# A delta-rule attention and feed-forward kernel: the per-chunk transfers merged, their DRAM layouts changed, and every engine's order rewritten

## The chip, the cores and the metric

The kernel runs on one core of a Trainium2 chip. The metric is device time in microseconds of one execution. Three executions of the kernel before took 555.11, 556.52 and 561.5 us; the median is 556.52 us.

## The reference

x has shape (4, 1024, 256), float32: 4 sequences (B), 1024 tokens (L), 256 channels (D), 4 heads of 64 channels (H). Cut to what matters:

```python
x = x + layernorm(attn(layernorm(x)))
x = x + layernorm(ffn(layernorm(x)))

# attn(h)
q, k, v = (silu(conv4(h @ W.T)) for W in (Wq, Wk, Wv))       # 4 taps, causal
beta = sigmoid(h @ Wb.T)
delta = delta_rule(l2norm(q), l2norm(k), v, beta)            # S += k^T u, in chunks; (I + strict_lower(beta k k^T))^-1
local = [fir(v, f) for f in (fir_s, fir_m, fir_l)]           # 3, 15 and 63 taps, causal
p = softmax((h @ gate_w + b) / temp) * (1 - 5 eps) + eps
o = p0*local_s + p1*local_m + p2*local_l + p3*delta + p4*v
return rmsnorm(o) * norm_w @ Wo.T

# ffn(x): token shift
xr, xk = mu * x + (1 - mu) * x_prev
return sigmoid(xr @ W_r.T) * (relu(xk @ W_k.T) ** 2 @ W_v.T)
```

## The kernel before

Everything is float32. The work is cut along the tokens into N = 16 chunks of C = 64. A "unit" is one head of one sequence; the 16 units of a chunk lie as U = 8 columns of blocks on the two halves of the 128 partitions.

There are three stages. In the **first** (functions named a_...), rows of x are loaded, normalised and transposed, v is projected and convolved, and its result is kept in SBUF for the filters (vwin) and stored to DRAM (v_scratch, by v_store). The transposed normalised rows are stored too (xnT_scratch). In the **filter stage** 64 fir_tile products with Toeplitz matrices (toep_in loads them) form the long filters. The **scan** follows, and overlaps it: for each chunk n, window_in loads the normalised rows, proj makes q and k, tap, conv, silu finish them, gram makes k k^T and k q^T, and gram_store writes k k^T to DRAM (gram_scratch). It is read back three ways: its diagonal (diag_in), for the norms; its four 16x16 diagonal blocks (block_in), into G_blk, one block a partition; and, for products_in, the parts right of them (G_low: 16 wide, four pieces, and G_off: 32 wide, two pieces).

The triangular inverse is made for four chunks at a time (a "group", GROUP = 4): blocks_scaled (L1153, DVE) scales G_blk, solve_begin and 15 solve_column steps (POOL, L568 to L587) solve the 16x16 blocks, solved_store writes them to DRAM (solved_scratch), and solved_in reads them for each chunk. low_first, low_second, off_first and off_second (PE, L1610 to L1642) widen the 16x16 inverses to 32 and 64 with G_low and G_off. scan_kq, scan_u and scan_so then advance the state S; the output goes through o_..., y_rows, residual, x_..., and the feed-forward part (ffn_...), and rows_out stores it. values_in and direct_in load v for a chunk, rows_in loads x.

All ordinary transfers are issued by the sync engine, whose queue is SPq, in one fixed order. Each engine's order is written out by hand at the end of its block as a list of pieces such as proj(8, 0, 1); an engine runs its list in order, and the semaphore waits inside a piece hold back everything behind it. In the list of SPq a chunk takes 28 transfers: window_in 2, gram_store 2, block_in 4, diag_in 2, products_in 6, solved_in 4, values_in 2, direct_in 2, rows_in 2, rows_out 2.

At the start PE's first transposes (a_xT, L1431) need the identity matrix in the constants (consts_load, L285) and DVE's first normalised rows (a_first, L1033). a_first stands behind gates_prepared on DVE, which waits for temperature() on ACT (L686); temperature() stands behind toep_clear_late() (L681).

Of the kernel before, what the change touches and what calls it, by code (L numbers as in the profile page):

```python
# [11 lines left out]
P = 128  # L12
B, L, D, H = 4, 1024, 256, 4
DK = D // H
C = 64
# [43 lines left out]
def build(nc, x, out, wgate, consts, smalls, wq, wk, wv, wo, wr, wfk, wfv, fl, fms):  # L59
    ctx = ExitStack()  # L60
    with ctx:
# [7 lines left out]
        v_dram = nc.dram_tensor("v_scratch", (N, C, PAIRS, B, P), F32, kind="Internal").ap()  # L69
# [72 lines left out]
        G_blk, Y_flat, prod = carve(seq, rest_, HALF, QTR), carve(seq, rest_, 2 * QTR * (HALF + 1)), carve(seq, rest_, 2 * QTR * QTR // 4)  # L142
# [9 lines left out]
        for i in range(RING):  # L152
            whole, at = (cva.rearrange("p a t -> p (a t)"), [0]) if i == 0 else (arena, low) if i == 1 else (seq, rest_) if i < 5 else (arena, high)
            atT.append(carve(whole, at, U, C))
# [7 lines left out]
        Y_tok, W_u, G_off, Q_off = take(2 * U, C), take(2 * U, C), take(2 * U, HALF), take(U, HALF)  # L162
        G_low, Q_low = carve(seq, rest_, 2 * U, HALF), sb("q_low", [P, U, HALF])
        beta_T = G_low[:, 0:2 * PAIRS * 2].rearrange("p u k -> p (u k)").rearrange("p (a k) -> p a k", k=P)
# [3 lines left out]
        G_low4 = G_low.rearrange("p (s u) k -> p s u k", s=2)  # L168
        G_off4 = G_off.rearrange("p (s u) k -> p s u k", s=2)
# [39 lines left out]
        x4 = x.rearrange("b (n t) c -> b n t c", t=C)  # L209
        out4 = out.rearrange("b (n t) c -> b n t c", t=C)  # L210
# [63 lines left out]
        def _(sp):  # L274
# [36 lines left out]

            v_dst = v_dram.rearrange("(n two) t r b k -> two t r b n k", two=2)

# [4 lines left out]
            def v_store(b):  # L318
                sp.wait_ge(s["a_vb"], b * 8 + 8)
                for pr in range(PAIRS):  # L320
                    for par in range(2):
                        sp.dma_start(v_dst[par][:, pr, b], vb2[b % 2][HH[par], :, pr, :]).then_inc(
                            s["vb_odd_stored" if b % 2 else "vb_even_stored"], 16)

            def window_in(m):
# [9 lines left out]
                for hf in range(HALVES):  # L335
                    sp.dma_start(xwin4[:, m % 2, hf], xnT_dram[:, hf, :, C * m:C * m + C + PAD]).then_inc(
                        s["window_odd_in" if m % 2 else "window_even_in"], 16)

            def values_in(n):
                if n == 0:  # L340
                    sp.wait_ge(s["fir_mm"], TILES)
                sp.wait_ge(s["vp"], n)
                for hh in range(2):
                    sp.dma_start(v_c[HH[hh]], v_dram[n][:, :, :, HH[hh]].rearrange("t r b d -> t (r b) d")).then_inc(s["v_in"], 16)

            def direct_in(n):
# [4 lines left out]
                for hh in range(2):  # L351
                    sp.dma_start(v_o[HH[1 - hh]], v_dram[n][:, :, :, HH[hh]].rearrange("t r b d -> t (r b) d")).then_inc(s["v_o_in"], 16)

            def rows_in(n):
# [4 lines left out]
                for bb in range(2):  # L359
                    sp.dma_start(x_in[HH[bb]], x4[bb::2, n].rearrange("j t c -> t j c")).then_inc(s["x_in"], 16)  # L360

            def rows_out(n):
                sp.wait_ge(s["y_out"], n + 1)
                for bb in range(2):
                    sp.dma_start(out4[bb::2, n].rearrange("j t c -> t j c"), y_out[HH[bb]]).then_inc(s["stored"], 16)

            def gram_store(m):
# [3 lines left out]
                for hh in range(2):  # L371
                    rows = bass.AP(g_dram.tensor, g_dram.offset + (m * P + hh) * U * C, [[2 * U * C, C], [1, U * C]])
                    sp.dma_start(rows, G_tok4[HH[hh], m % 2].rearrange("p u k -> p (u k)")).then_inc(
                        s["g_odd_stored" if m % 2 else "g_even_stored"], 16)

            def block_in(m):

                g, i = divmod(m, GROUP)
                sp.wait_ge(s["g_odd_stored" if m % 2 else "g_even_stored"], 32 * (m // 2 + 1))
                sp.wait_ge(s["solved"], g)  # L380
                for half in range(2):
                    for e in range(2):
                        at_, row = 32 * i + 16 * half, HALF * half + QTR * e
                        src = bass.AP(g_dram.tensor, g_dram.offset + m * P * U * C + row * 2 * U * C + row,
                                      [[C, 2 * U], [2 * U * C, QTR], [1, QTR]])
                        sp.dma_start(G_blk[at_:at_ + 2 * U, QTR * e:QTR * e + QTR], src).then_inc(s["g_blk_in"], 16)  # L386
# [5 lines left out]
            def diag_in(n):  # L392
                sp.wait_ge(s["g_odd_stored" if n % 2 else "g_even_stored"], 32 * (n // 2 + 1))
# [7 lines left out]
            def products_in(n):  # L401

                landed = s["low_odd_in" if n % 2 else "low_even_in"]
                sp.wait_ge(s["g_odd_stored" if n % 2 else "g_even_stored"], 32 * (n // 2 + 1))
                if n < 2:
                    sp.wait_ge(s["state_zero"], 5)
# [3 lines left out]
                for hh in range(2):  # L410
                    rows = slice(C * hh, C * hh + HALF)
                    src = bass.AP(g_dram.tensor, g_dram.offset + n * P * U * C + hh * U * C + HALF,
                                  [[2 * U * C, HALF], [C, U], [1, HALF]])
                    sp.dma_start(G_off4[rows, n % 2], src).then_inc(landed, 16)
# [1510 lines left out]
```

## Time and profile before

| | us |
|---|---|
| median of three executions | 556.52 |
| the profiled execution | 555.37 |
| its span, first to last instruction | 553.4 |
| PE busy | 493.1 |
| VectorE (DVE) busy | 386.7 |
| ScalarE (ACT) busy | 338.0 |
| GpSimd (POOL) busy | 330.3 |

The mean granted TensorE clock was 0.973 of full. The device time of an execution holds about 2 us beside the span. The share of busy time is an average over stages with different limits. An engine's busy time does not count the issuing of transfers, so SPq has no row there; its issues are read from the order of time and from the rows of a tensor.

### The profile page before, as it was taken

The page shows a single profiled execution, that of the slowest core. Times are in us where ns is not written, and L with a number is a line of the kernel's source. Part 1 is how long each engine was busy: PE and PEld are TensorE (multiplying, and loading weights), DVE is VectorE, ACT ScalarE, POOL GpSimd, SP SyncE. Part 2 cuts the span into 40 slices and gives each one's busy share as a digit, 9 for nine tenths or more (in the row PEclk, how much of TensorE's full clock was granted, in tenths as well). Part 3 has the DMA queues.
Part 4 walks back from the last instruction along what each step waited for, and adds up shares of the span by engine and source line. Part 5 has one row for each costly group of instructions (what it writes and reads, how often), then busy time and mean ns, then how long its engine had stood idle before and what let it go on. Part 6 is the DMA issues. An engine that isn't in the chain of part 4 may idle for free.

```text
span 553.4 us, 23792 instructions
## 1 busy us (share of the span) xinstructions
PE 493.1 (89%) x9588; PEld 393.6 (71%) x9588; DVE 386.7 (70%) x1001; ACT 338.0 (61%) x965; POOL 330.3 (60%) x411
## 2 busy tenths in 40 slices
PE   0799969999999889789899999999979899999974
PEld 0677747667777667677787878887757778878763
DVE  4599994558678874773768788779663567666564
ACT  4499993114443664364666776585763577587762
POOL 6788404873335880485665379755567876756853
PEclk9999988999999999997999999999997899999998
DMA  8984445999443463454544453543443144343011
GB/s 278 233 262 135 153 154 138 227 221 190 86 72 78 79 144 49 87 91 73 121 83 89 90 109 67 128 72 61 84 102 58 32 119 98 83 95 80 23 39 38
DMA packets 155740, 61.11 MB, mean 110 GB/s; under 512 B 125040, under 2 KB 147440, under 8 KB 155632
## 3 DMA queue, kind: packets, MB, share of 16 engines
q1 hardware_dynamic: 155632, 59.61, 48.4%
q8 instruction: 76, 1.25, 0.9%
q14 instruction: 32, 0.26, 0.2%
HBM read 40.62 MB, written 18.95 MB: 108 GB/s over the span
## 4 chain that ended last, share of the span: by engine, by line
PE 34%; issue 18%; SPq 15%; POOL 15%; DVE 10%; DMA 3%; ACT 3%; POOLq 0%; DVEq 0%; ACTq 0%
PE bank L1497 9%; PE bank L1558 6%; POOL arena L543 3%; PE bank L1701 3%; PE bank L1442 2%; SPq L436 2%; SPq L386 2%; PE bank L1594 2%; DVE cva L1045 2%; PE bank L1506 2%; SPq L419 2%; PE bank L1738 2%; POOL arena L605 2%; SPq L398 1%; PE bank L1454 1%
## 5 line engine op out<-in xcount | busy, mean ns | idle before, releaser
L1125 DVE SCALAR_TENSOR_TENSOR arena<-bank,small,arena 128x256 f32<-128x256 f32 x192 | 91.2, 481 | 11.8 <-ACT arena L765 7.1
L516 POOL TENSOR_TENSOR seq<-seq 128x256 f32<-128x256 f32 x32 | 23.3, 728 | 64.0 <-DVE seq L1106 56.8
L1106 DVE TENSOR_TENSOR seq<-bank,seq 128x384 f32<-128x384 f32 x64 | 34.7, 555 | 25.9 <-PE bank L1497 21.9
L1497 PE MATMUL bank<-arena 128*64 128x192 f32 x512 | 50.8, 334 | 0.1
L765 ACT ACTIVATE arena<-bank,small 128x256 f32<-128x256 f32 x64 | 29.7, 471 | 29.2 <-PE bank L1558 29.0
L543 POOL TENSOR_TENSOR arena<-seq,powers 128x16 f32<-128x16 f32 x16 | 46.5, 2908 | 0.1
L1497 PEld LDWEIGHTS bank<-arena 128*64 128x64 f32 x512 | 33.3, 136 | 10.3 <-issue 4.1
L1558 PE MATMUL bank<-arena,w_k 128*128 128x268 f32 x128 | 37.0, 419 | 3.8 <-DMA arena<-xnT_scratch 2.5
L625 POOL TENSOR_TENSOR arena<-arena,neg_half 128x8 f32<-128x8 f32 x15 | 25.1, 1671 | 23.0 <-DVE arena L1213 22.9
L1558 PE MATMUL bank<-arena,w_q 128*128 128x268 f32 x128 | 35.8, 403 | 0.0
L1738 PE MATMUL bank<-seq,w_fk 128*128 128x256 f32 x120 | 32.1, 414 | 1.2 <-DVE seq L1265 1.0
L841 ACT ACTIVATE arena<-arena 128x64 f32<-128x64 f32 x128 | 32.2, 336 | 1.6 <-DMA arena<-v_scratch 1.1
L1701 PE MATMUL bank<-w_o,arena 128*128 128x256 f32 x120 | 31.3, 406 | 0.0
L1558 PEld LDWEIGHTS bank<-arena,w_k 128*128 128x128 f32 x128 | 23.3, 198 | 10.2 <-issue 3.5
L759 ACT ACTIVATE fir<-bank 128x512 f32<-128x512 f32 x16 | 9.5, 596 | 32.7 <-PE bank L1506 32.7
L1701 PE MATMUL bank<-w_r,seq 128*128 128x256 f32 x120 | 29.4, 388 | 0.0
L1701 PE MATMUL bank<-w_fv,seq 128*128 128x256 f32 x120 | 29.2, 386 | 0.0
L587 POOL TENSOR_TENSOR seq<-seq 128x30 f32<-128x30 f32 (+7 forms) x60 | 26.2, 436 | 4.7
L1738 PEld LDWEIGHTS bank<-seq,w_fk 128*128 128x128 f32 x120 | 23.4, 203 | 5.4 <-DVE seq L1265 1.8
L1265 DVE SCALAR_TENSOR_TENSOR seq<-seq,small,arena 128x256 f32<-128x256 f32 x60 | 26.7, 498 | 0.3
L1454 PE MATMUL bank<-cst,seq 128*128 128x128 f32 x128 | 20.8, 299 | 6.4 <-ACT fir L723 5.6
L1558 PEld LDWEIGHTS bank<-arena,w_q 128*128 128x128 f32 x128 | 22.3, 191 | 4.9 <-issue 1.5
(231 smaller groups left out, 1432.7 us busy)
## 6 DMA issues: line engine op xcount, KB each, us to landing
arena<-v_scratch SPq DMA_DIRECT2D x64, 128.0 KB, 3.2
arena<-fl SPq DMA_DIRECT2D x32, 192.0 KB, 4.8
arena<-fms SPq DMA_DIRECT2D x32, 192.0 KB, 5.9
arena<-xnT_scratch SPq DMA_DIRECT2D x32, 134.0 KB, 2.9
gram_scratch<-arena SPq DMA_DIRECT2D x32, 128.0 KB, 2.5
arena<-x SPq DMA_DIRECT2D x32, 128.0 KB
out<-arena SPq DMA_DIRECT2D x30, 128.0 KB
xnT_scratch<-seq SPq DMA_DIRECT2D x2, 1027.0 KB, 8.3
```

The source lines that it names most:

```text
L543: pool.tensor_tensor(rk, ssel[:, slot_of(n)], powers[:, :, :], ALU.pow).then_inc(s["norms"], 1)
L587: last = pool.tensor_tensor(into, into, part, ALU.add)
L765: act.activation(cv[:, t], proj_bank(m, t)[:, 0:B * (C + PAD)].rearrange("p (b t) -> p b t", b=B)[:, :, PAD:], ACT.Copy, scale=conv_w[:, 1 ...
L841: last = act.activation(vp[:, u, :], v_c[:, u, :], ACT.Copy, scale=rk[:, 0, u:u + 1])
L1106: nc.vector.tensor_tensor(fprod[:, q % (2 * FPAIRS), :], bank[fir_bank(q)][:, 0:2 * ROW], fgate[:, q // (TILES // 2), :], ALU.mult).then_i ...
L1125: nc.vector.scalar_tensor_tensor(cv[:, t], ps[:, :, j:j + C], conv_w[:, 1 - t // 2, t % 2, j:j + 1], cv[:, t], ALU.mult, ALU.add).then_inc ...
L1265: nc.vector.scalar_tensor_tensor(dst[:, hf].rearrange("p (b t) -> p b t", b=B), dx[:, hf].rearrange("p (b t) -> p b t", b=B), mu[:, i, hf: ...
L1454: last = nc.tensor.transpose(bank[4 + pr][:, P * k:P * k + P], vT[:, pr, at_:at_ + P], ident)
L1497: last = mm(out_[HH[i], 1 - hh], vwin[:, P * pr + 64 * hh + d, :], toep[:, g % NB, :, :, cin, :], start=True, stop=True)
L1558: last = mm(proj_bank(m, 2 * kind + g)[:, 0:B * (C + PAD)], w["kq"[kind]][:, kh, P * g:P * g + P], xwin4[:, m % 2, kh], start=(kh == 0), s ...
L1701: last = mm(dst[:, 256 * j:256 * j + 256], lhs[:, kh, P * j:P * j + P], wt[:, kh, :], start=(kh == 0), stop=(kh == 1))
L1738: last = mm(k_bank(n)[:, 256 * oh:256 * oh + 256], w["fk"][:, kh, P * oh:P * oh + P], xk[:, kh, :], start=(kh == 0), stop=(kh == 1))
```

## The change

The host gives a second copy of x, x_rows, in which the rows of a chunk lie as the SBUF tile wants them, and it undoes the same layout on the output. v_scratch is laid out so that a chunk's values are whole rows of 2 KB. G_low and G_off are replaced by one tile, G_all, which takes the whole gram of a chunk. G_blk takes 32x32 blocks of the gram in place of two 16x16 ones. What was loaded or stored by half of the partitions goes in one transfer over all of them. By the lines below, a chunk takes 16 transfers: window_in 1, gram_store 1, block_in 2, diag_in 2, products_in 1, solved_in 4, values_in 1, direct_in 2, rows_in 1, rows_out 1. G_blk moves from seq to arena, atT of slot 1 from arena to seq, and the memset of G_low goes. Semaphore counts follow. The lists of pieces of all five engines are new.

```diff
-        v_dram = nc.dram_tensor("v_scratch", (N, C, PAIRS, B, P), F32, kind="Internal").ap()
+        v_dram = nc.dram_tensor("v_scratch", (N // 2, 2, 2, C, U * DK), F32, kind="Internal").ap()
...
-        G_blk, Y_flat, prod = carve(seq, rest_, HALF, QTR), ...
+        G_flat, Y_flat, prod = carve(arena, low, 2 * QTR * (HALF + 1)), ...
+        G_blk = G_flat[:, 0:HALF * HALF].rearrange("p (i c) -> p i c", c=HALF)
...
             def v_store(b):
                 for pr in range(PAIRS):
-                    for par in range(2):
-                        sp.dma_start(v_dst[par][:, pr, b], vb2[b % 2][HH[par], :, pr, :]).then_inc(
+                    for hh in range(2):
+                        dst = bass.AP(v_dram.tensor, v_dram.offset + hh * P * row + (pr * B + b) * DK, [[row, P], [2 * P * row, N // 2], [1, DK]])
+                        sp.dma_start(dst, vb2[b % 2][:, :, pr, HH[hh]]).then_inc(
...
             def window_in(m):
-                for hf in range(HALVES):
-                    sp.dma_start(xwin4[:, m % 2, hf], xnT_dram[:, hf, :, C * m:C * m + C + PAD])...
+                sp.dma_start(xwin4[:, m % 2].rearrange("p h b t -> p (h b) t"),
+                             xnT_dram.rearrange("p h b l -> p (h b) l")[:, :, C * m:C * m + C + PAD])...
...
             def values_in(n):
-                for hh in range(2):
-                    sp.dma_start(v_c[HH[hh]], v_dram[n][:, :, :, HH[hh]].rearrange("t r b d -> t (r b) d"))...
+                src = bass.AP(v_dram.tensor, v_dram.offset + (n // 2 * 2 * P + n % 2 * C) * row, [[P * row, 2], [row, C], [1, row]])
+                sp.dma_start(v_c.rearrange("p u d -> p (u d)"), src).then_inc(s["v_in"], 16)
...
             def rows_in(n):
-                for bb in range(2):
-                    sp.dma_start(x_in[HH[bb]], x4[bb::2, n].rearrange("j t c -> t j c")).then_inc(s["x_in"], 16)
+                sp.dma_start(x_in, x_rows[n]).then_inc(s["x_in"], 16)
...
             def rows_out(n):
-                for bb in range(2):
-                    sp.dma_start(out4[bb::2, n].rearrange("j t c -> t j c"), y_out[HH[bb]]).then_inc(s["stored"], 16)
+                sp.dma_start(out[n], y_out).then_inc(s["stored"], 16)
...
             def gram_store(m):
-                for hh in range(2):
-                    rows = bass.AP(g_dram.tensor, g_dram.offset + (m * P + hh) * U * C, [[2 * U * C, C], [1, U * C]])
-                    sp.dma_start(rows, G_tok4[HH[hh], m % 2].rearrange("p u k -> p (u k)"))...
+                rows = bass.AP(g_dram.tensor, g_dram.offset + m * P * U * C, [[U * C, 2], [2 * U * C, C], [1, U * C]])
+                sp.dma_start(rows, G_tok4[:, m % 2].rearrange("p u k -> p (u k)"))...
...
             def block_in(m):
                 for half in range(2):
-                    for e in range(2):
-                        at_, row = 32 * i + 16 * half, HALF * half + QTR * e
...
-                                      [[C, 2 * U], [2 * U * C, QTR], [1, QTR]])
-                        sp.dma_start(G_blk[at_:at_ + 2 * U, QTR * e:QTR * e + QTR], src).then_inc(s["g_blk_in"], 16)
+                    at_, row = 32 * i + 16 * half, HALF * half
...
+                                  [[C, 2 * U], [2 * U * C, HALF], [1, HALF]])
+                    sp.dma_start(G_blk[at_:at_ + 2 * U], src).then_inc(s["g_blk_in"], 16)
...
             def products_in(n):
-                for hh in range(2):
...
-                    sp.dma_start(G_off4[rows, n % 2], src).then_inc(landed, 16)
-                    for half in range(2):
...
-                        sp.dma_start(G_low4[rows, n % 2, :, QTR:HALF], src).then_inc(landed, 16)
+                src = bass.AP(g_dram.tensor, g_dram.offset + n * P * U * C, [[U * C, 2], [2 * U * C, C], [1, U * C]])
+                sp.dma_start(G_all4[:, n % 2].rearrange("p u k -> p (u k)"), src).then_inc(landed, 16)
...
             def rows_out_half(j):
-                for bb in range(2):
-                    sp.dma_start(out4[2 * j + bb, N - 1], y_out[HH[bb], j]).then_inc(s["stored"], 16)
+                sp.dma_start(out[N - 1, :, j], y_out[:, j]).then_inc(s["stored"], 16)
...
-            rows_of(0, 0); small_load(); rows_of(0, 1); rows_of(1, 0); rows_of(1, 1); wv_load(); weight_load(0); wgate_load(); weight_load(1)
-            weight_load(2); weight_load(3); weight_load(4); consts_load(); weight_load(5); ...
+            rows_of(0, 0); small_load(); consts_load(); rows_of(0, 1); weight_load(0); wv_load(); weight_load(1); rows_of(1, 0); rows_of(1, 1)
+            weight_load(2); wgate_load(); weight_load(3); weight_load(4); ...
...
-            gram_store(6); solved_in(1); block_in(5); block_in(6); diag_in(5); diag_in(4); gram_store(7); solved_in(2); block_in(7); direct_in(1)
-            window_in(9); solved_in(3); products_in(2); diag_in(6); window_in(10); diag_in(7); rows_in(1); values_in(2); direct_in(2); products_in(3)
+            solved_in(1); values_in(2); block_in(5); diag_in(5); products_in(2); diag_in(4); gram_store(6); gram_store(7); direct_in(1); block_in(6)
+            block_in(7); solved_in(2); window_in(10); diag_in(6); solved_in(3); products_in(3); direct_in(2); rows_in(1); window_in(11); diag_in(7)
...
             def scan_zero():
-                pool.memset(G_low, 0.0).then_inc(s["state_zero"], 1)
...
             def blocks_scaled(g):
-                by_row = d2_blk.rearrange("p a (i o) -> p (a i) o", o=1).broadcast_to((P, HALF, QTR))
+                by_row = d2_blk.rearrange("p a (i o) -> p (a i) o", o=1).broadcast_to((P, HALF, HALF))
                 nc.vector.scalar_tensor_tensor(G_blk, G_blk, -1.0, by_row, ALU.mult, ALU.mult).then_inc(s["g_scaled"], 1)
...
-            toep_clear_late(); temperature(); a_xT_out(0, 0); ...
+            temperature(); toep_clear_late(); a_xT_out(0, 0); ...
...
-            gram_out(5, 0); fir_block(15); values(0); silu(6, 1); ...
+            fir_block(14); values(0); tap(5, 1); ... tap(7, 0); fir_block(15); ...
...
-            fir_product(8); wo_centred(); fir_product(9)
+            gates_mixed(); wo_centred(); fir_product(0); fir_product(1)
...
             def low_first(n):
-                        last = mm(bank[3][rows, QTR * u:QTR * u + QTR], G_low4[upper, n % 2, u], ...
+                        last = mm(bank[3][rows, QTR * u:QTR * u + QTR], G_all4[upper, n % 2, u, HALF * half:HALF * half + HALF], ...
...
             def off_first(n):
-                        last = mm(bank[3][low, HALF * u:HALF * u + HALF], G_off4[top, n % 2, u], Y_tok4[top, n % 2, u, 0:HALF],
+                        last = mm(bank[3][low, HALF * u:HALF * u + HALF], G_all4[top, n % 2, u, HALF:C], Y_tok4[top, n % 2, u, 0:HALF],
```

## Rows read from the trace of the kernel before

**Rows 1.** Page, part 1: engine, busy us (share of the span), instructions.

```profile
PE 493.1 (89%) x9588; PEld 393.6 (71%) x9588; DVE 386.7 (70%) x1001; ACT 338.0 (61%) x965; POOL 330.3 (60%) x411
```

**Rows 2.** Stretches: length, busy us of each engine (instructions), granted clock, DMA share, GB/s.

```profile
0.00:20.00 20.00, 3.44 (x12) 2.79 (x13) 7.55 (x34) 7.89 (x5) 14.41 (x20) 1.00 0.94 267
...
205.10:249.60 44.50, 37.46 (x1155) 30.16 (x1149) 29.18 (x66) 21.56 (x63) 19.43 (x25) 0.96 0.45 73
...
249.60:260.00 10.40, 9.63 (x243) 7.82 (x244) 3.10 (x8) 4.99 (x18) 4.76 (x11) 0.67 0.50 89
...
387.60:411.10 23.50, 20.37 (x553) 17.06 (x552) 14.10 (x32) 16.40 (x56) 12.95 (x10) 1.00 0.43 86
...
411.10:450.00 38.90, 33.63 (x902) 28.09 (x903) 21.60 (x54) 20.87 (x63) 30.06 (x49) 0.87 0.38 82
...
450.00:505.00 55.00, 53.16 (x1447) 44.09 (x1446) 37.52 (x97) 40.88 (x134) 38.03 (x36) 1.00 0.35 76
```

**Rows 3.** SPq's waits, 180 to 250 us: us in total, times, longest.

```profile
SPq L436 <- DMA solved_scratch<-seq: 0.5, 1, 0.5
```

**Rows 4.** Issues of gram_scratch: ns of one, min/median/max; first and last start.

```profile
L386 SPq DMA_DIRECT2D seq<-gram_scratch x64: 308/449/1932, 145.4 to 409.2; - x64
...
L373 SPq DMA_DIRECT2D gram_scratch<-arena x32: 452/594/1570, 141.0 to 405.5; - x32
```

**Rows 5.** SPq in order of time: start, us, line, transfer, count.

```profile
205.11 2.51 SPq L436 DMA_DIRECT2D arena<-solved_scratch  x4
...
248.20 0.92 SPq L419 DMA_DIRECT2D seq<-gram_scratch  x2
...
387.69 1.12 SPq L373 DMA_DIRECT2D gram_scratch<-arena  x2
...
407.90 1.78 SPq L386 DMA_DIRECT2D seq<-gram_scratch  x4
```

**Rows 6.** The chain that ended last, in order of time: start, us, what.

```profile
200.66 4.43 DMA solved_scratch<-seq
...
248.69 1.63 DMA seq<-gram_scratch
...
409.24 1.83 DMA seq<-gram_scratch
```

**Rows 7.** All engines in order of time, start of the span.

```profile
2.02 5.32 ACT L681 ACTIVATE arena<-powers 128x6144 f32<-128x6144 f32 x1
...
7.25 0.19 ACT L686 ACTIVATE small<-small 128x1 f32<-128x1 f32 x1
...
9.10 0.67 SPq L285 DMA_DIRECT2D cst<-consts  x1
...
12.01 1.37 DVE L1033 TENSOR_SCALAR seq<-seq,mv_a,rs_a 128x256 f32<-128x256 f32 x4
...
15.78 1.12 PE L1431 MATMUL bank<-cst,seq 128*128 128x128 f32 x4 [15.78 <-DMA cst<-consts]
```

**Rows 8.** DMA issues: transfer, count, KB each, median us from issue to landing.

```profile
arena<-v_scratch SPq DMA_DIRECT2D x64, 128.0 KB, 3.2
...
gram_scratch<-arena SPq DMA_DIRECT2D x32, 128.0 KB, 2.5
...
v_scratch<-seq SPq DMA_DIRECT2D x8, 256.0 KB, 4.2
...
small<-smalls SPq DMA_DIRECT2D x1, 16.5 KB, 3.6
```

**Rows 9.** SPq, ACT and PE in order of time.

```profile
87.21 3.59 SPq L322 DMA_DIRECT2D v_scratch<-fir  x4
...
94.67 0.60 ACT L759 ACTIVATE fir<-bank 128x512 f32<-128x512 f32 x1 [6.32 <-PE bank L1506]
...
209.90 0.73 PE L1610 MATMUL bank<-arena,seq 16*32 16x16 f32 x64
```

**Rows 10.** Groups of instructions: busy us, mean ns of one, idle before.

```profile
L1165 DVE SCALAR_TENSOR_TENSOR seq<-seq 128x512 f32<-128x512 f32 x4 | 2.8, 697 | 0.1
```

More of the change, by code:

```diff
@@ new lines, in _ @@
+            solved_in(1); values_in(2); block_in(5); diag_in(5); products_in(2); diag_in(4); gram_store(6); gram_store(7); direct_in(1); block_in(6)
+            block_in(7); solved_in(2); window_in(10); diag_in(6); solved_in(3); products_in(3); direct_in(2); rows_in(1); window_in(11); diag_in(7)
+            products_in(4); gram_store(8); values_in(3); solved_store(1); rows_in(2); solved_in(4); block_in(8); products_in(5); solved_in(5)
+            direct_in(3); window_in(12); gram_store(9); direct_in(4); diag_in(8); values_in(4); rows_in(3); rows_out(0); diag_in(9); products_in(6)
@@ new lines, in _ @@
+            block_in(9); solved_in(6); gram_store(10); values_in(5); diag_in(10); block_in(10); rows_out(1); direct_in(5); window_in(13); rows_in(4)
+            gram_store(11); products_in(7); solved_in(7); block_in(11); window_in(14); direct_in(6); values_in(6); diag_in(11); rows_in(5)
+            rows_out(2); gram_store(12); window_in(15); diag_in(12); values_in(7); products_in(8); direct_in(7); block_in(12); solved_store(2)
+            rows_in(6); solved_in(8); products_in(9); rows_out(3); solved_in(9); gram_store(13); direct_in(8); diag_in(13); rows_out(4); values_in(8)
@@ new lines, in _ @@
+            block_in(13); rows_in(7); products_in(10); direct_in(9); gram_store(14); solved_in(10); rows_out(5); block_in(14); diag_in(14)
+            values_in(9); rows_in(8); gram_store(15); products_in(11); block_in(15); solved_in(11); diag_in(15); direct_in(10); rows_in(9)
+            rows_out(6); values_in(10); products_in(12); values_in(11); rows_in(10); solved_store(3); direct_in(11); rows_out(7); solved_in(12)
+            solved_in(13); products_in(13); rows_in(11); values_in(12); direct_in(12); rows_out(8); products_in(14); solved_in(14); values_in(13)
@@ L482, in _ @@
+            direct_in(13); rows_out(9); rows_in(12); solved_in(15); rows_in(13); values_in(14); rows_out(10); direct_in(14); products_in(15)
+            rows_in(14); values_in(15); direct_in(15); rows_out(11); rows_out(12); rows_in(15); rows_out(13); rows_out(14); rows_out_half(0)
+            rows_out_half(1)
+            sp.wait_ge(s["stored"], 16 * N + 16)
         @block.gpsimd
@@ L576, in solve_column @@
                 done = 2 * STEPS * g + 2 * j
[L577 removed]
+                below = G_diag[:, :, j + 1:, j:j + 1].broadcast_to((P, 2, rows, cols))
                 above = Y_diag[:, :, j:j + 1, 0:cols].broadcast_to((P, 2, rows, cols))
```

488 lines of the change are left out of this document (232 added, 256 removed).

## The prediction

> **What bounds the kernel now.** First I read the page's shares, then the span cut into stretches, then the sync queue's own waits, then the chain of waits. By shares TensorE (PE) is the busiest engine, 493.1 of 553.4 us [rows 1], so at most 60.3 us of idle time can be removed from it. The stretches show where that idle time lies [rows 2]: PE is at work for 3.44 of the first 20 us, for 37.46 of 44.5 us between 205.1 and 249.6, for 20.37 of 23.5 and 33.63 of 38.9 us between 387.6 and 450, and for 53.16 of 55 us after that. So there are three places with a hole: the start, the entry into the scan, and the fourth group of chunks. The rest is PE's own work, which the change leaves as it is.
>
> What holds the two later holes? Between 180 and 250 us the sync queue (SPq) waits for anything at all for only 0.5 us [rows 3]: it issues transfers one behind the other. By its median an issue costs 0.449 us for a small piece of a gram and 0.594 for a full one of 128 KB, and up to 1.9 us now and then [rows 4]. From 205.11 to 249.12 us I count 64 issues, 0.69 us each with the stalls, and from 387.69 to 409.7 us 30, 0.73 each (first and last row of both [rows 5]). The chain runs through them: from the solved blocks' store at 200.66 to products_in(3), whose last transfer lands at 250.3 and lets low_first(3) start, and again up to a gram block that lands at 411.07 [rows 6].
>
> The profiled execution took 555.37 us (span 553.4), 1.15 us under the median of 556.52. The sum is made against 555.37.
>
> **Start.** PE's first transpose waits for the constants until 15.78; their transfer is issued twelfth, at 9.10 [rows 7]. Now it is third, at about 1.8, and with the slowest landing seen for it (6.6 us) it is there by 8.4. What is late next is DVE's a_first, which runs from 12.01; the transpose needs two of its four, so 12.7. That chain moves too: ACT's temperature() stood behind a clearing of 5.32 us and DVE's first work stood behind it (7.25). Now it runs first; its data is issued at 1.24 and lands after 3.6 us [rows 7, 8], so it ends at about 5.05, 2.4 us earlier, and a_first's second ends at 10.3. The clearing then ends at about 10.4, under a_first. Gain: 3.1 us if DVE did not move at all, 5.5 if all of it does. I take 5, as DVE's chain has nothing else ahead of it.
>
> **Fewer issues.** By the diff a chunk has 16 transfers where it had 28: one fewer each for window, gram store, values, rows in, rows out; two for block_in (2 for 4), five for products_in (1 for 6). With 0.45 us for a small issue and 0.6 for a full one this is 2 x 0.45 + (6 x 0.45 - 0.6) + 5 x 0.6 = 6.0 us of queue time a chunk. Of the pieces that ran between 205 and 249 us, 22 issues go (products 10, block 6, gram 2, window 2, rows 1, values 1): 10.5 us so reckoned, 15.2 by the stretch's 0.69. Between 387.7 and 409.7, 14 go (products 5, block 4, gram 2, values, rows in, rows out): 6.9 us, or 10.2 by its 0.73. This is not yet gain: in those stretches PE can only fill its holes. In and after the first one they are 7.0 us idle, and the granted clock was 0.96 and 0.67 of full [rows 2], so at most 0.04 x 44.5 + 0.33 x 10.4 = 5.2 us lost to half clock (1.2 for 2.4 GHz) behind the idle time: 12.2 together. In and after the second they are 3.1 + 5.3 idle and 0.13 x 38.9 = 5.1 by the clock: 13.5. PE is already 84 to 87% busy there and many small groups wait on ACT and DVE, so I take about two thirds and a half: 8 and 6. Bounds: 0 and 12.2, 0 and 13.5.
>
> **Bigger transfers.** products_in lands 256 KB, not 96. The row nearest in kind is a 128 KB load at 3.2 us, the nearest in size a 256 KB store at 4.2; the old pieces' issues took 0.45, and for their landing I take the 1.83 us that the last piece took at 409.24 [rows 4, 6, 8]. From the first issue the old one needed 6 x 0.45 + 1.8 = 4.5 us, the new one 0.6 + 3.2 to 4.2: nothing. gram_store had two of 2.5 us, 0.6 apart, so 3.1 to the end; as one of 256 KB it lands after 3.1 to 4.2: 0 taken, 1.1 as a bound for each of the four that a solve waits for. v_store keeps four issues of its 256 KB, but in pieces of 256 B for 512. The last set is issued from 87.21 and takes 4.2 us to land; it is followed by ACT's first fir copy at 94.67 [rows 8, 9]. Should it land 4 us later, PE meets it only at fir_turn(4), now behind fir_tile(15): 0 taken, 0 to 3 as bounds. The Trainium skill speaks against this piece ("DMA: Bandwidth & Descriptors", Specifications): below 512 B a transfer is a read-modify-write and off line rate. By it the upper end, 3 us, would be the term, and the sum 3 us higher.
>
> **Wider blocks.** blocks_scaled works on 128x1024 for 128x512 of 0.697 us [rows 10], four times, ahead of each solve. By length it adds 0.7 us; each lies on the path only when its solve is late. 1 us in all; bounds 0 and 2.8. The solve's products, PE's matmuls and their shapes stay; one memset of POOL goes.
>
> **The new order.** wo_centred moves ahead of the first filter product, into DVE's idle time: 0. ACT's values(0) moves ahead of fir_block(15), where it can wait for POOL's first norms: 0, at most 3 us. products_in(2) passes two gram stores, products_in(15) falls behind rows_out(10) and direct_in(14): both ahead of need by what the lists show, 0. The last stores are two issues for four: -0.6.
>
> Sum: 555.4 - 5 - 8 - 6 - 0.6 + 1 = 536.8; I forecast **537 us**.
>
> **Rivals.**
> - Everything fills: PE loses all idle time and half clock named. 555.4 - 5.5 - 12.2 - 13.5 - 0.6 = 523.6. For it: the queue relief of 10 to 15 us covers the first hole. Against: the groups that wait on DVE and ACT.
> - The relief is hidden: PE is 84% busy there, so what ends a stretch may be PE with ACT and DVE, SPq only being named last; or merged issues cost as much as their parts. Only the start remains: 555.4 - 5 - 0.6 + 1 = 550.8. For it: PE's share. Against: 0.5 us of waits in 70, and that a full gram transfer cost 0.594, no multiple of a small piece's 0.449 [rows 3, 4]. By the Trainium skill ("DMA: Bandwidth & Descriptors", Issuing engines are not separate DMA queues) the sequencer's time to start a DMA is usually small beside the DMA itself, which gives this outcome; the trace has 0.449 beside 1.83 us for one, but 64 of them in a row.
> - Slower: PE's fixed list now asks for low_first of a group's first chunk too early. From the last solve step to that matmul it took from 200.66 to 209.90 us in group 0: the store's 4.43, four issues and a landing [rows 6, 9], some 9 us that PE had filled with other work. Each of the groups 1 to 3 on which PE stood would cost up to 9. One is repaid by the start (about 560); from the second on the kernel is slower: 550.8 + 18 = 568.8. For it: wider blocks ahead of each solve, all lists new. Against: the chain has a transfer ahead of a low_first only at 248.69, and the queue now has room.
>
> **Chances.** Forecast case 0.56, own range 528 to 546. All fills 0.12, hidden 0.22, slower 0.10. A measurement here tells about 1% from no change, so faster means below 551: 0.56 + 0.12 + half of the hidden case, 0.78; within 1% 0.13; slower 0.09. The range leaves out the slower case and the outermost of the first rival: 525 to 554.
>
> **What would show it.** First PE instruction at 10 to 11 us. SPq with waits again between 180 and 250 us; PE idle there and in 387 to 450 roughly halved and fewer half-clock stretches; a products_in issue near 0.6 us that lands in 3 to 4. Wrong if SPq still issues back to back there, if PE's idle time turns up behind DVE or POOL instead, or if low_first of chunks 4, 8 or 12 is what PE waits for.

## The result, and the profile after

The changed kernel takes **633.5 us** by the median of four runs (626.61 to 636.0), beside 555.82 for the kernel before: ratio 1.135, 95% interval [1.123, 1.147]. The forecast was 537, so the sign was wrong. The profiled execution took 626.61 us, span 624.8, 71.4 us longer than the span before. TensorE is busy 508.6 us for 493.1 [rows 1]: 15.5 us more for the same matmuls, at a mean granted clock of 0.904 for 0.973. The other 55.9 us are idle time. Medians here are over all executions of a kernel and ratios over those in the chip's faster state alone, so a ratio is not exactly the quotient of two medians.

The page of the changed kernel, shares and chain:

```profile
PE 508.6 (81%) x9588; PEld 413.4 (66%) x9588; DVE 390.2 (62%) x1001; ACT 336.7 (54%) x965; POOL 329.4 (53%) x410
...
DMA 28%; PE 23%; SPq 13%; POOL 12%; issue 9%; DVE 7%; ACT 7%; POOLq 0%; DVEq 0%; ACTq 0%
DMA gram_scratch<-arena 15%; PE bank L1481 6%; PE bank L1542 4%; SPq L423 4%; DMA arena<-v_scratch 4%; DMA arena<-gram_scratch 4%; SPq L381 3%; POOL arena L528 2%; SPq L393 2%; DMA arena<-x_rows 2%; PE bank L1685 2%; PE bank L1578 2%; POOL arena L544 2%; PE bank L1426 1%; DMA solved_scratch<-seq 1%
```

The same shares of the kernel before:

```profile
PE 34%; issue 18%; SPq 15%; POOL 15%; DVE 10%; DMA 3%; ACT 3%; POOLq 0%; DVEq 0%; ACTq 0%
```

Transfers in flight are 28% of the chain, where they were 3% before, and more than half of that is one kind, the store of a gram. Its stretches (length, busy time and count of PE, PEld, DVE, ACT, POOL, granted clock, DMA share, GB/s):

```profile
0.00:20.00 20.00, 7.73 (x33) 6.49 (x34) 11.01 (x41) 10.29 (x10) 15.80 (x21) 1.00 0.95 261
...
200.00:250.00 50.00, 36.93 (x1009) 30.81 (x1007) 21.20 (x48) 19.64 (x58) 7.73 (x5) 0.83 0.32 81
...
450.00:500.00 50.00, 31.03 (x801) 26.14 (x793) 21.03 (x48) 18.57 (x60) 20.25 (x27) 0.76 0.26 63
```

The start did improve (7.73 us of work in the first 20 for 3.44 [rows 2]). Later PE is idle for 26 and 38% of the two other stretches, with half clock on top (granted 0.83 and 0.76). They are to be set beside the same work of the kernel before, not beside the same time: at 450 us the changed kernel is at its 6264th matmul, which was reached there before 391 us. The some 800 matmuls that follow took 36.7 us before, 6.3 of them idle, and take 50 now, 19 of them idle. The DMA engines are not full there: 0.26 of their time. So something is slow without being busy. The queue's own waits (us, times, longest):

```profile
SPq L381 <- DMA gram_scratch<-arena: 40.8, 8, 8.3
...
SPq L393 <- DMA gram_scratch<-arena: 19.1, 4, 6.7
```

L381 is block_in and L393 diag_in. Both wait until gram_store (L369) has landed, and for the first chunks the list puts them right behind it. The chain in order of time (start, us, what) shows how long that is:

```profile
147.60 7.94 DMA gram_scratch<-arena
...
200.14 14.09 DMA gram_scratch<-arena
...
236.66 14.36 DMA gram_scratch<-arena
```

A gram store takes 7.94 us to land where its two halves took 2.5 each by the median [rows 8], and 14 us when others are under way (at 236.66 it is one of two gram stores). While it flies SPq stands in front of block_in, and nothing behind it is issued. Who waited on a transfer, on the other engines:

```profile
DVE seq L1143 <- DMA arena<-gram_scratch: 29.3, 4, 10.2
ACT arena L826 <- DMA arena<-v_scratch: 26.3, 4, 11.7
...
DVE seq L1126 <- DMA arena<-gram_scratch: 17.0, 3, 8.2
...
ACT arena L858 <- DMA arena<-x_rows: 13.0, 2, 8.3
```

L1143 opens blocks_scaled, L1126 is k_sums, L826 values. In this list stand transfers whose own patterns do not begin with 2: L1143 waits for block_in, L858 for rows_in, which goes over 128 rows. block_in lands after 3.1 us by the median, and no sooner where the kernel is fast (3.2 us in split3 below), but it is issued late. Median landings of v_store, all of it ahead of the first gram store, and of the solved blocks' store, which stands among the merged transfers (KB each, us to landing):

```profile
v_scratch<-seq SPq DMA_DIRECT2D x8, 256.0 KB, 4.0
v_scratch<-fir SPq DMA_DIRECT2D x8, 256.0 KB, 4.3
...
solved_scratch<-seq SPq DMA_DIRECT2D x4, 512.0 KB, 8.3
```

The store of the solved blocks was on the chain with 4.43 us before [rows 6] and took 3.8 by the median; its code is unchanged, and it takes 8.3.

### The profile page after: what moved, and what is told of

Same layout as the page of the kernel before. It is cut to its first block, busy times and chain, and to the rows that moved or that the text cites. A ratio compares the mean times of both kernels' runs of the same rounds, so it can differ in the third digit from the quotient of the medians.

```text
span 624.8 us, 23598 instructions
## 1 busy us (share of the span) xinstructions
PE 508.6 (81%) x9588; PEld 413.4 (66%) x9588; DVE 390.2 (62%) x1001; ACT 336.7 (54%) x965; POOL 329.4 (53%) x410
## 4 chain that ended last, share of the span: by engine, by line
DMA 28%; PE 23%; SPq 13%; POOL 12%; issue 9%; DVE 7%; ACT 7%; POOLq 0%; DVEq 0%; ACTq 0%
DMA gram_scratch<-arena 15%; PE bank L1481 6%; PE bank L1542 4%; SPq L423 4%; DMA arena<-v_scratch 4%; DMA arena<-gram_scratch 4%; SPq L381 3%; POOL arena L528 2%; SPq L393 2%; DMA arena<-x_rows 2%; PE bank L1685 2%; PE bank L1578 2%; POOL arena L544 2%; PE bank L1426 1%; DMA solved_scratch<-seq 1%
## 5 line engine op out<-in xcount | busy, mean ns | idle before, releaser
L502 POOL TENSOR_TENSOR seq<-seq 128x256 f32<-128x256 f32 x32 | 23.3, 727 | 60.3 <-DVE seq L1091 58.4
L1542 PE MATMUL bank<-arena,w_k 128*128 128x268 f32 x128 | 41.2, 466 | 16.2 <-DVE seq L1118 15.3
L1481 PE MATMUL bank<-arena 128*64 128x192 f32 x512 | 48.0, 334 | 0.2 <-DVE seq L1091 0.2
L826 ACT ACTIVATE arena<-arena 128x64 f32<-128x64 f32 x128 | 32.2, 337 | 27.0 <-DMA arena<-v_scratch 26.3
L1542 PEld LDWEIGHTS bank<-arena,w_k 128*128 128x128 f32 x128 | 27.2, 227 | 22.5 <-issue 16.9
L1481 PEld LDWEIGHTS bank<-arena 128*64 128x64 f32 x512 | 35.1, 139 | 9.8 <-issue 4.7
L1685 PE MATMUL bank<-w_r,seq 128*128 128x256 f32 x120 | 32.3, 417 | 0.0
L1542 PEld LDWEIGHTS bank<-arena,w_q 128*128 128x128 f32 x128 | 24.0, 202 | 11.9 <-issue 8.3
L1578 PE MATMUL bank<-arena 64*64 64x128 f32 x320 | 24.4, 297 | 5.8 <-ACT arena L776 5.8
L531 POOL TENSOR_TENSOR arena<-gates,arena 128x8 f32<-128x8 f32 x16 | 5.9, 368 | 44.0 <-DVE arena L1187 43.1
L1685 PEld LDWEIGHTS bank<-w_o,arena 128*128 128x128 f32 x120 | 23.0, 201 | 8.1 <-ACT arena L811 4.5
L1654 PE MATMUL bank<-arena 64*64 64x64 f32 x512 | 20.6, 237 | 9.1 <-DVE arena L1181 7.6
```

Source lines behind the costliest of these rows:

```text
L826: last = act.activation(vp[:, u, :], v_c[:, u, :], ACT.Copy, scale=rk[:, 0, u:u + 1])
L1481: last = mm(out_[HH[i], 1 - hh], vwin[:, P * pr + 64 * hh + d, :], toep[:, g % NB, :, :, cin, :], start=True, stop=True)
L1542: last = mm(proj_bank(m, 2 * kind + g)[:, 0:B * (C + PAD)], w["kq"[kind]][:, kh, P * g:P * g + P], xwin4[:, m % 2, kh], start=(kh == 0), s ...
L1578: last = mm(bank[2][q, P * u:P * u + P], kq[slot_of(m)][q, G4 * g + u, 0, :], kq[slot_of(m)][q, G4 * g + u], start=True, stop=True)
L1685: last = mm(dst[:, 256 * j:256 * j + 256], lhs[:, kh, P * j:P * j + P], wt[:, kh, :], start=(kh == 0), stop=(kh == 1))
```

## The theory and its rivals

**Few engines.** The three merged transfers have a DRAM pattern whose outermost dimension is 2: [[U*C, 2], [2*U*C, C], [1, U*C]] for gram_store and products_in, [[P*row, 2], [row, C], [1, row]] for values_in. If a transfer is shared out by its outermost dimension, each of the three runs on 2 of 16 DMA engines. By the Trainium skill ("DMA: Bandwidth & Descriptors", Why a DMA increments its semaphore by 16 and not by 1) this is so: the number of engines is the largest one up to 16 that divides the slowest dimension of both sides, and a transfer issued by the sync queue's hardware path takes the lowest-numbered ones. The prediction had not weighed that rule.

**Rivals.** One transfer of 256 KB is slower than two of 128 KB whatever its pattern; or the new order of pieces is what hurts; or only the gram store matters, as the one that the queue waits for.

## The experiments

**lay.** A kernel of its own: 256 KB between SBUF (128 partitions x 2 KB) and DRAM, each transfer awaited before the next is issued, only the DRAM pattern changed.

```
view = [[(P // k + PADROW) * W, k], [W, P // k], [1, W]]   # PADROW = 1; k = 2, 4, 8, 16;  k = 128: [[W, P], [1, W]]
```

> No attention at all: only transfers of 256 KB (128 rows of 2 KB between SBUF and DRAM), one at a time, whose DRAM side is written with a slowest dimension of 2, 4, 8, 16 or 128, and the same bytes as two transfers of 64 rows. Theory 'few engines': the slowest dimension sets how many of the 16 DMA engines carry the transfer, so 2 takes about 8 us from issue to landing as the changed kernel's gram stores do (7.94, 7.97, 7.72 us), 4 about 5, 8 about 3.5, 16 and 128 about 3, and the pair of 64 rows about 3.5. Rival 'size': 256 KB takes about as long however it is written, all five within 1 us of each other.

SPq in order of time (start, us of the issue; each k a store and then a load; the row at 67.22 begins k = 128, the one at 71.73 the same bytes as two transfers of 64 rows):

```profile
26.77 0.67 SPq L44 DMA_DIRECT2D scratch_o<-tile  x1
34.62 0.55 SPq L44 DMA_DIRECT2D back<-scratch_o  x1
42.19 0.57 SPq L44 DMA_DIRECT2D scratch_o<-tile  x1
48.08 0.53 SPq L44 DMA_DIRECT2D back<-scratch_o  x1
53.35 0.61 SPq L44 DMA_DIRECT2D scratch_o<-tile  x1
57.36 0.59 SPq L44 DMA_DIRECT2D back<-scratch_o  x1
61.22 0.59 SPq L44 DMA_DIRECT2D scratch_o<-tile  x1
64.10 0.55 SPq L44 DMA_DIRECT2D back<-scratch_o  x1
67.22 0.34 SPq L44 DMA_DIRECT2D scratch_o<-tile  x1
69.25 0.33 SPq L44 DMA_DIRECT2D back<-scratch_o  x1
71.73 0.48 SPq L44 DMA_DIRECT2D scratch_pair<-tile  x1
...
74.64 0.46 SPq L44 DMA_DIRECT2D back<-scratch_pair  x1
```

The distances are the landings. Store: 7.85 us with an outermost size of 2, 5.89 with 4, 4.01 with 8, 2.88 with 16, 2.03 with 128. Load: 7.57, 5.27, 3.86, 3.12, 2.48. Two later rounds in the same run give these within 0.2 us. The same bytes, one issue each: the pattern alone makes a factor of 2.4 to 2.7 between 2 and 16. Size as such is no price: the two halves take 2.91 (store) and 3.05 (load) to the end, one transfer over 128 rows less.

How many engines carry a transfer can be read too. While one is alone in flight, the DMA share, the mean over 16 engines, tells how many are at work. Stretches inside the stores with k = 2, 4, 8 and 16 (length, POOL, clock, DMA share, GB/s):

```profile
28.50:34.00 5.50, 0.00 (x0) 1.00 0.13 42
...
43.50:47.50 4.00, 0.00 (x0) 1.00 0.24 62
...
54.80:57.00 2.20, 0.00 (x0) 1.00 0.43 107
...
62.50:63.90 1.40, 0.00 (x0) 1.00 0.67 179
```

2 of 16 is 0.125 and 4 of 16 is 0.25: the store with an outermost size of 2 keeps two engines busy and the one with 4 four. With 8 the share is 0.43, not much under the half. For 128 it is 0.64 (68.2 to 69.1 us), about as for 16, so the 0.85 us between these two stores is not a matter of how many engines work, and its cause stays open.

**split3.** The changed kernel with each of the three split again by hh, everything else of the change kept: 19 issues a chunk for 28 before.

```
-                src = bass.AP(g_dram.tensor, g_dram.offset + n * P * U * C, [[U * C, 2], [2 * U * C, C], [1, U * C]])
-                sp.dma_start(G_all4[:, n % 2].rearrange("p u k -> p (u k)"), src).then_inc(landed, 16)
+                for hh in range(2):
+                    src = bass.AP(g_dram.tensor, g_dram.offset + (n * P + hh) * U * C, [[2 * U * C, C], [1, U * C]])
+                    sp.dma_start(G_all4[HH[hh], n % 2].rearrange("p u k -> p (u k)"), src).then_inc(landed, 16)
...
```

(likewise gram_store and values_in, and the counts that are awaited)

> The changed kernel with gram_store, values_in and products_in each as two transfers of 64 partitions (19 issues a chunk in place of 16); all lists as changed. Theory 'few engines': the slow landings go and the forecast's sum comes back, 530 to 550 us. Rival 'order' (the new lists make engines wait at the wrong place): it stays at 610 us or more. Rival 'size' (256 B pieces in v_store, 2 KB pieces, wider blocks): it stays above 600 too, for the bytes are the same.

540.12 us (534.59 to 543.8), ratio 0.966 [0.958, 0.973]; once more beside other kernels (split3_again): 541.82, 0.967 [0.962, 0.972]. It is faster than both kernels, and it has the new lists, the wider blocks and the 256 B pieces, so none of these hurts by itself. 17 points of ratio, 93 us by the medians, hang on the outermost 2 of three transfers. Its page:

```profile
PE 485.6 (90%) x9588; PEld 395.9 (74%) x9588; DVE 392.2 (73%) x1001; ACT 336.1 (63%) x965; POOL 332.3 (62%) x410
...
PE 44%; POOL 17%; issue 12%; DVE 8%; ACT 6%; SPq 6%; DMA 6%; POOLq 0%; DVEq 0%; ACTq 0%
```

DMA is down from 28% of the chain to 6. The queue's waits for a gram store at block_in and diag_in are 5.6 and 1.9 us for 40.8 and 19.1. The landings of its gram halves and its solved blocks:

```profile
gram_scratch<-arena SPq DMA_DIRECT2D x32, 128.0 KB, 2.8
...
solved_scratch<-seq SPq DMA_DIRECT2D x4, 512.0 KB, 3.2
```

The solved blocks' store, untouched in both, lands after 3.2 us for 8.3.

**before_gram1.** The kernel before with nothing but gram_store merged.

```
-                for hh in range(2):
-                    rows = bass.AP(g_dram.tensor, g_dram.offset + (m * P + hh) * U * C, [[2 * U * C, C], [1, U * C]])
-                    sp.dma_start(rows, G_tok4[HH[hh], m % 2].rearrange("p u k -> p (u k)")).then_inc(
+                rows = bass.AP(g_dram.tensor, g_dram.offset + m * P * U * C, [[U * C, 2], [2 * U * C, C], [1, U * C]])
+                sp.dma_start(rows, G_tok4[:, m % 2].rearrange("p u k -> p (u k)")).then_inc(
```

> The kernel before, old lists, with one thing changed: gram_store is one transfer over 128 partitions whose DRAM side has a slowest dimension of 2. Theory 'few engines': each of 16 gram stores lands after about 8 us in place of 3, three quarters of them are waited for by SPq with everything queued behind: 570 to 600 us. Rival 'order': the lists are the old ones, so 556 within 1%. Rival 'size': 554 to 560.

592.61 us, ratio 1.064 [1.057, 1.070]: one issue less in 28, and some 35 us more, with the old lists. What the two other merges would cost with those lists was not measured. The queue's waits name the place again:

```profile
SPq L385 <- DMA gram_scratch<-arena: 43.4, 10, 7.4
...
SPq L397 <- DMA gram_scratch<-arena: 17.2, 3, 8.1
```

**split_gram, split_values, split_products.** The changed kernel with one of the three split, the other two left merged.

> The changed kernel with gram_store alone split again into its two halves hh, 64 rows each; values_in and products_in stay merged, in two rows of access pattern of outermost size 2. Few engines: the gram stores land after some 3 us instead of 7.4 to 8 and the queue's waits for them go. The kernel before with the merged gram store alone lost 37 us, and all three merges together cost 93 us against the same kernel with all three split, so gram_store should give back at least 37 here, to about 590, and up to 50 if its transfers also hold up the others. Rival (the loads were the cost: the scan waits for products and values, and gram_store only stood where it was named): 615 or more, less than 20 us given back.

> The changed kernel with values_in alone split into its two halves. Few engines: a values load lands after some 3 us instead of about 8, but it is a transfer that only ScalarE's values step waits for (26 us of waits in the trace of the changed kernel, off the bound in part): 615 to 628. Rival (each slow transfer also costs all others on the two engines it uses, by the same amount whichever one it is): a third of the 93 us, so about 602.

> The changed kernel with products_in alone split into its two halves. Few engines: VectorE waited 29.3 + 17.0 us for these products; they would land after some 3 to 4 us instead of 8 to 10, worth 10 to 25 us: 608 to 623. Rival (as above, a third for each): about 602. If the three kernels with one split give back much less than 93 us in sum, the three merges hide behind each other, and the queue that waits for one is the queue that issues the others.

| merged with outermost size 2 | us, median | ratio to before |
|---|---|---|
| none (split3) | 540.12 | 0.966 [0.958, 0.973] |
| values, products (split_gram) | 585.62 | 1.043 [1.038, 1.048] |
| gram, products (split_values) | 600.11 | 1.071 [1.066, 1.076] |
| gram, values (split_products) | 599.18 | 1.071 [1.067, 1.075] |
| all three (the change) | 633.5 | 1.135 [1.123, 1.147] |

Each set of runs had the kernel before beside it (medians 555.82 to 560.04 us), so the ratios are what is to be compared.

The gram split came out as expected. The other two gave back more than expected for them, 6.4 points each, and met the rival of equal thirds. The expectation for the products was also read wrongly from the trace: VectorE's waits at L1143 and L1126 are for block_in and diag_in. What does wait for the products is PE's low_first. The changed kernel's trace names it as waiting for them once, for 1.1 us. The trace has no landing for a transfer with an outermost 2, so a wait for one can be hidden in time that it puts down to nothing; but PE's whole idle time ahead of all 16 low_first, whatever ended it, is 7.6 us in the changed kernel and 6.8 with the products split. Yet splitting them is worth 36 us. So a slow transfer costs others more than its own reader. The store of the solved blocks, the same code in all of them, shows it: by the median it lands after 3.2 us with none of the three merged, 4.9, 5.8 and 5.6 with two of them (in the order of the table), and 8.3 with all; in the kernel before it lands after 3.8, and after 4.7 in before_gram1. The three single gains add up to 9.2 + 6.4 + 6.4 = 22 points for 17 points of all three together: the last one added costs more than the first. The change's own ratio enters this excess of 5 points twice, with 1.2 points to either side, so the excess is about twice its uncertainty.

**lay_share.** Again a kernel of its own, loads only: from a pattern of 2 x 64 rows (named slow in the rows) and from 128 rows (named fast), alone and together; a small marker load is issued when the awaited ones have landed.

> No part of the attention: 256 KB loads of 128 partitions x 2 KB, the slow kind from a DRAM pattern of 2 x 64 rows, the fast kind from 128 rows, alone, in pairs and mixed; a small marker load is issued when the wait ends, so the distance of two issues is the landing. Alone: slow 7.6 us, fast 2.4 to 3. If all slow transfers run on the same two engines, two slow ones together take some 7.6 + 6 = 13 to 14 us, and a fast one issued right behind a slow one lands only after 7 to 8 us, as its share on those two engines stands behind. If each slow one gets engines of its own: 8 us for the pair and for a pair of a slow and a fast one 3 to 4 us until the fast one is there. Two fast ones together: 4 to 5 us.

```profile
46.36 0.54 SPq L43 DMA_DIRECT2D slow<-scratch_slow  x1
54.10 0.27 SPq L43 DMA_DIRECT2D mark<-x  x1
55.27 0.33 SPq L43 DMA_DIRECT2D fast<-scratch_fast  x1
57.77 0.25 SPq L43 DMA_DIRECT2D mark<-x  x1
58.91 1.07 SPq L43 DMA_DIRECT2D slow<-scratch_slow  x2
71.95 0.25 SPq L43 DMA_DIRECT2D mark<-x  x1
...
77.49 0.50 SPq L43 DMA_DIRECT2D slow<-scratch_slow  x1
78.03 0.47 SPq L43 DMA_DIRECT2D fast<-scratch_fast  x1
85.46 0.25 SPq L43 DMA_DIRECT2D mark<-x  x1
```

Alone a 2 x 64 load takes 7.74 us and a 128-row load 2.50. A pair of 128-row loads takes 3.23, a pair of 2 x 64 loads 13.04: these do not go side by side, the second adds 5.3. And a 128-row load issued behind a 2 x 64 one is there only 7.43 us after its issue (7.84 and 7.46 in two later rounds). The DMA share tells whether the queue lets one transfer through at a time or the engines are the same ones. Inside the pair of 2 x 64 loads, and early and late in the mixed pair:

```profile
60.00:71.00 11.00, 0.00 (x0) 1.00 0.13 46
...
79.50:80.50 1.00, 0.00 (x0) 1.00 0.63 217
80.50:81.50 1.00, 0.00 (x0) 1.00 0.12 39
```

With two 2 x 64 loads under way the share is still that of two engines. In the mixed pair the 128-row load does start beside the other (0.63 of 16 engines), and from 80.5 us to the landing at 85.46 only two engines' worth is at work. So all 2 x 64 transfers share the same two engines, and each 128-row transfer has a share of its bytes behind them. The Trainium skill ("DMA: Bandwidth & Descriptors", Why a DMA increments its semaphore by 16 and not by 1) has the lowest-numbered engines for all of them; the trace agrees in that they are the same ones, and does not show their numbers. An estimate from this: three such transfers a chunk hold those engines for 3 x 5.3 = 15.9 us. In the changed kernel values_in is issued 16 times from 178.7 to 580.8, one in 26.8 us. Those two engines are then taken for 59% of the time by these three alone, while the mean over all 16 stands at 0.32 and 0.26 in the two stretches above. That is the busy share that did not look like a bound.

**values_128.** split3 with values_in as one transfer again, but from a scratch in which its 128 rows lie one behind the other; v_store pays with 8 issues a sequence for 4.

```
-                for hh in range(2):
-                    sp.dma_start(v_c[HH[hh]].rearrange("p u d -> p (u d)"), v_dram[n // 2, hh, n % 2]).then_inc(s["v_in"], 16)
+                src = bass.AP(v_dram.tensor, v_dram.offset + n * P * row, [[row, P], [1, row]])
+                sp.dma_start(v_c.rearrange("p u d -> p (u d)"), src).then_inc(s["v_in"], 16)
```

> The changed kernel with gram_store and products_in split in two, and values_in as ONE transfer, but from a scratch laid out so that its 128 rows lie one behind the other (outermost size 128). v_store pays for it in the filter stage: 8 issues of 64 partitions a batch row in place of 4. 18 issues a chunk in place of 19. Few engines: a merged load is as good as two halves when its outermost size is 128, so 536 to 542 us, no slower than the kernel with three splits (540). Rival (one transfer of 256 KB is itself slower than two of 128 KB, whatever its pattern): some 20 to 30 us slower, as with the merged values in two rows (33 us).

540.73 us, 0.969 [0.966, 0.972], beside 541.82 for split3 run with it: equal. The merged load lands after 3.6 us:

```profile
arena<-v_scratch SPq DMA_DIRECT2D x16, 256.0 KB, 3.6
```

For values_in the merge is harmless, the outermost 2 is not. The rival of size falls inside the kernel too. The 16 issues that it saves in the scan brought nothing measurable, but v_store has 16 more in the filter stage.

**before_start.** The kernel before with consts_load third and temperature() ahead of toep_clear_late().

> The kernel before with two pieces moved: consts_load third in SPq's list, temperature ahead of the late clearing on ACT. The prediction's first term: first PE instruction at 10.3 us for 15.8 and 3 to 5.5 us gained, 550 to 553 us. Rival: the first stage is bound by DVE and ACT behind it and the gain is eaten, 555 to 557.

554.91 us, 0.994 [0.991, 0.998], so 3.3 us of the 5 that were taken (interval 1.3 to 5.2, which has the 5 in it).

**split3_oldlists, before_newlists.** The orders of pieces swapped: split3 with the lists of before, and before with the new lists.

> The changed kernel with all three transfers split in two (19 issues a chunk in place of 28) and all engines' orders of pieces as in the kernel before. If the fewer issues are what took that kernel from 556 to 540 us, and the new orders only give the start's 3 us measured alone: about 543. If the new orders were needed to use the room in the queue: 550 to 555. If the new order costs something on its own: below 540.

> The kernel before, all its 28 issues a chunk and its layouts, with every engine's order of pieces as in the changed kernel. With the fewer issues and the new orders both: 0.967 of before; with the fewer issues alone: 0.975; the start's two moves alone: 0.994. If the two add up, the new orders are worth 0.8% here too, start included: 0.990 to 0.994, about 552 us. If the new orders only pay because the queue has room, the 28 issues fall behind in the order made for 15: 1.00 or above.

| ratio to before | old lists | new lists |
|---|---|---|
| 28 issues a chunk | 1 | 1.016 [1.007, 1.025] |
| 19 issues a chunk | 0.975 [0.971, 0.980] | 0.966 [0.958, 0.973] |

The start's two moves belong to the new lists. With the queue relieved the new lists are worth 0.9 points, of which the start has 0.6; the 0.9 is no larger than its own uncertainty (0.9), so beyond the start nothing is shown. With 28 issues they cost 1.6 points [0.7, 2.5], some 9 us, and 2.2 without the start's gain. What in them needs the room was not followed further.

## Why the prediction was wrong, point by point

- **The failing step is "Bigger transfers".** It took a landing of 3.2 to 4.2 us for 256 KB from rows of transfers over 64 and 128 rows [rows 8] and gave products_in and gram_store nothing each; values_in got no line of its own. The landing is 7.6 to 7.9 us alone, 14 in company, as the transfer runs on 2 engines of 16; the three merges cost 93 us (633.5 for 540.12). The rows were right for what they measured; they were chosen by bytes, and the pattern differed in the one respect that mattered. The step's own bound, 1.1 us for each of four gram stores, missed for a second reason: not only the solve waits for them but also the queue, at 12 places for 59.9 us in all. That wait was in the code, as block_in and diag_in often stand right behind gram_store.
- **Start, 5 us:** about 3.3. The first PE instruction comes at 11.50, not at 10.3 (15.78 before). VectorE's chain did begin 2.4 us earlier, but its first instruction took 1.21 us (below), and a_first came only 1.4 us earlier. "DVE's chain has nothing else ahead of it" was the slip: GpSimd's clearing up to 6.31 was. (The constants were issued thirteenth, not twelfth; nothing rests on it.)
- **Fewer issues, 8 and 6 us:** the mechanism holds where landings are unharmed, but the idle time was not "roughly halved". In split3 SPq waits again between 180 and 250 us (its six waits there sum to 19.2 us, where rows 3 have 0.5). PE's idle time from 205 to 250 us is 3.84 us for 7.44. In the prediction's other window, 387 to 450, it is 8.41 us for 8.40; split3 is further on in its work there. Followed by the count of matmuls, the work of 205.1 to 249.6 us has 4.7 us of idle time for 7.0, and that of 387.6 to 450 has 6.1 for 8.4. With the first 20 us (12.3 for 16.6) this is all that the idle time fell by, 8.9 us, from 60.3 [rows 1] to 51.4 (a second trace of the same kernel, split3_again, has 55.0). The other 7.5 us of the shorter span are PE's own work, 485.6 us for 493.1 at the same mean clock (0.973), which the prediction took as fixed. They came with the new lists (split3_oldlists: busy 492.9, idle 50.7); why was not followed. The new transfers with the old lists gave 2.5 points, 14 us, with 9 of the 12 issues removed. That this is the 14 of the sum is partly luck: the sum had 12 issues fewer.
- **Issue cost:** right. A products_in issue takes 0.53 us by the median for the 0.6 taken; its landing was wrong.
- **Wider blocks, +1:** 1.226 us for 0.697 [rows 10], 0.5 more for the 0.7 taken, four times. What of it reached the total was not measured.
- **v_store in pieces of 256 B, 0:** right. It lands after 4.0 and 4.3 us for 4.2 before [rows 8]. By the Trainium skill's line on transfers under 512 B ("DMA: Bandwidth & Descriptors", Specifications) the prediction would have added 3 us; the landings do not show them.
- **New order, 0:** right with room in the queue, as 0.3 points beyond the start's own term cannot be told from nothing; wrong in general, as with 28 issues the same order costs 1.6 points.
- **Rivals.** The slower one named PE's early low_first, up to 9 us for each of three groups. PE's idle time ahead of all 16 of them is 7.6 us for 5.4 before. Its mechanism did not occur, and the loss of 78 us is six times the 13 that it gave. That the relief is hidden (550.8) is refuted by split3, and that everything fills (523.6) too, for the kernel whose landings are unharmed.

Sum with the three transfers over 64 rows: 536.8 forecast, 538.78 the profiled execution of split3. That they agree so well is partly luck, as the start was taken 1.7 us too large and nearly half of the gain in split3's trace is PE's shorter busy time, which no term has. Against the change itself one term is missing, of 93 us.

## What to carry to other kernels

Before merging transfers, write down the outermost dimension of both access patterns: with 2 in front, a transfer of 128 partitions ran on two DMA engines of 16 here. Put the halves into two issues, or lay the scratch out so that all 128 rows follow each other; both were free of the loss here (540 to 542 us). A low mean DMA share says nothing about two engines out of 16, and the price of one such transfer is paid also by the others that have bytes on these two and by the queue that stands behind it. Set two traces side by side by the work done, not by the time. Take a landing from a row of the same pattern, not of the same size, and read an issue list for what stands directly behind the transfer that gets slower.

## What the runs showed of the hardware

A 256 KB transfer whose DRAM pattern is 2 x 64 rows keeps two DMA engines of 16 busy (share 0.13), and one of 4 x 32 rows four (0.24). Two loads of 2 x 64 rows take 13.04 us where one takes 7.74, at the same share of 0.13, and a 128-row load behind one of them 7.43 for 2.50: the two engines are always the same ones.

At the start of split3, in order of time:

```profile
1.09 5.22 POOL L482 MEMSET arena<- 128x6144 f32 x1
...
5.12 1.21 DVE L1058 TENSOR_SCALAR small<-small 128x2 f32<-128x2 f32 x1 [5.12 <-ACT small L673]
...
6.37 0.17 DVE L1059 TENSOR_SCALAR mix_scale<-small 128x2 f32<-128x2 f32 x1
```

The same first instruction in before_newlists, and in the kernel before:

```profile
5.53 0.80 DVE L1071 TENSOR_SCALAR small<-small 128x2 f32<-128x2 f32 x1 [5.53 <-ACT small L686]
...
7.55 0.17 DVE L1071 TENSOR_SCALAR small<-small 128x2 f32<-128x2 f32 x1 [7.55 <-ACT small L686]
```

VectorE's instruction on 128x2 took 1.21 us, and its neighbour of the same shape 0.17. It ended at 6.33, just behind POOL's clearing at 6.31. Nine traces have temperature() moved to the front. In them the instruction begins between 5.11 and 5.53 us and always ends at 6.33 or 6.34; in the three with the old order it begins at 7.55, behind the clearing, and takes 0.17. So it waits for the end of the clearing. The Trainium skill ("SBUF — State Buffer", SBUF: two separate sides) has a port pair that VectorE, in some of its modes, and GpSimd take exclusively, for a whole instruction. The traces agree with such a lock, and do not show the mode or the port. The wait is 1.0 us of the 1.2 by which the first PE instruction missed the forecast 10.3.
